# Cutting the low-part subtract of a table in two, with a compare between the halves

## The edit

From the third duo on, the low part of each table is made in two steps, first chunks 0 to 3 and then chunks 4 to 7 (512 columns each). Before, the first table's subtract stood behind compare 3 and the second table's behind compare 6. Now the first table's halves stand behind compares 3 and 4, the second's behind compares 5 and 6. The waits are made ahead of the first half, and the signal that the low part is ready is given by the second. This concerns the low parts of tables 5 to 13, nine tables; the lists of the first two duos are as they were.

```diff
-LOWS = [{3: (0,)}, {3: (1, 2), 5: (3,), 6: (4,)}]
-LOWS += [{3: range(DUO_AT[j + 1], DUO_AT[j + 1] + 1), 6: range(DUO_AT[j + 1] + 1, DUO_AT[j + 2])}
-         for j in range(2, DUOS - 1)] + [{}]
+ALL = slice(0, HOT_CHUNKS)
+LOWER, UPPER = slice(0, HOT_CHUNKS // 2), slice(HOT_CHUNKS // 2, HOT_CHUNKS)
+LOWS = [{3: [(0, ALL)]}, {3: [(1, ALL), (2, ALL)], 5: [(3, ALL)], 6: [(4, ALL)]}]
+for j in range(2, DUOS - 1):
+    at = {}
+    for n, i in enumerate(range(DUO_AT[j + 1], DUO_AT[j + 2])):
+        at[3 + 2 * n] = [(i, LOWER)]
+        at[4 + 2 * n] = [(i, UPPER)]
+    LOWS.append(at)
+LOWS.append({})
...
-            def split_low(i):
-                dve.wait_ge(high_ready, i + 1)
-                if i >= 4:
-                    dve.wait_ge(duo_done, duo_of(i - 4) + 1)
-                nc.vector.tensor_tensor(low[i % 4][:], whole[i % WHOLES][:], high[i % 4][:].bitcast(F32), ALU.subtract
-                                        ).then_inc(low_ready, 1)
+            def split_low(i, chunks):
+                if chunks is not UPPER:
+                    dve.wait_ge(high_ready, i + 1)
+                    if i >= 4:
+                        dve.wait_ge(duo_done, duo_of(i - 4) + 1)
+                done = nc.vector.tensor_tensor(low[i % 4][:, chunks, :], whole[i % WHOLES][:, chunks, :],
+                                               high[i % 4][:, chunks, :].bitcast(F32), ALU.subtract)
+                if chunks is not LOWER:
+                    done.then_inc(low_ready, 1)
...
-                    for i in LOWS[j].get(c, ()):
-                        split_low(i)
+                    for i, chunks in LOWS[j].get(c, ()):
+                        split_low(i, chunks)
```

## The program it belongs to

```python
e = jnp.stack([tbl_0[ids[:, 0]], ..., tbl_31[ids[:, 31]]], axis=1)   # 512 samples x 32 tables x 128
dot = jnp.einsum('bnd,bmd->bnm', e, e)
z = dot[:, iu, ju]                                                   # 496 pairs of tables, iu < ju
h = jnp.concatenate([z, dense_ctx], axis=1)                          # 512 columns
h = jnp.maximum(h @ W_top1 + b_top1, 0.0)
h = jnp.maximum(h @ W_top2 + b_top2, 0.0)
y = h @ W_top3
```

## Baseline

| | |
|---|---|
| median of 3 runs | 123.85 us (122.95 to 124.66) |
| profiled execution, its own time | 123.2 us |
| span of the profiled execution | 121.4 us |
| TensorE matmul busy | 111.1 us (92%) |
| VectorE busy | 90.9 us (75%) |
| ScalarE busy | 87.3 us (72%) |
| low subtract (L342), 14 times | 17.0 us in all, 1217 ns each |
| share of the chain that ended last | PE 80%, ACT 8%, DMA 5% |

### One profiled run, no edit

The page is one execution under the profiler, slowest core; times in us unless marked ns, Lnnn a source line. Parts: engine busy times, 40 slices in busy tenths (PEclk is TensorE's granted clock), DMA queues, the critical chain, the costliest instruction groups (busy, mean ns, idle before and its releaser), DMA issues.

```text
span 121.4 us, 3882 instructions
## 1 busy us (share of the span) xinstructions
PE 111.1 (92%) x1606; PEld 94.5 (78%) x1606; DVE 90.9 (75%) x216; ACT 87.3 (72%) x210; POOL 77.6 (64%) x78
## 2 busy tenths in 40 slices
PE   4939998999999999999999899999999979797993
PEld 4926765778888888888897798989798859696990
DVE  3077979999999997979906699994999498729001
ACT  4055997395895979979596889866998599368322
POOL 2777788868777787778777677777767774000000
PEclk9997799999999999999999999999999999999999
DMA  2899967896979879699412122221212122000000
GB/s 65 255 396 396 324 189 279 212 381 151 313 258 259 338 177 297 124 225 367 117 43 69 45 69 50 57 57 49 69 45 65 51 62 59 0 5 0 0 0 1
DMA packets 8035, 17.96 MB, mean 148 GB/s; under 512 B 3153, under 2 KB 3921, under 8 KB 7890
## 3 DMA queue, kind: packets, MB, share of 16 engines
q1 hardware_dynamic: 5282, 12.93, 32.4%
q0 software_dynamic: 2304, 4.72, 14.7%
q10 hardware_dynamic: 432, 0.07, 0.3%
HBM read 17.45 MB, written 0.00 MB: 144 GB/s over the span
## 4 chain that ended last, share of the span: by engine, by line
PE 80%; ACT 8%; DMA 5%; issue 3%; DVE 2%; SPq 1%; DVEq 0%; ACTq 0%
PE hidden_ps L561 23%; PE gram_ps L561 17%; PE gram_ps L618 10%; PE hidden_ps L630 10%; PE turned L544 7%; ACT pairs L469 5%; DMA whole<-hot_tables_dram 5%; PE turned L630 3%; PE hidden_ps L602 2%; PE hidden_ps L647 2%; PE gram_ps L602 2%; PE gram_ps L696 1%; PE hidden_ps L654 1%; PE hidden_ps L526 1%; DVE one_hot L335 1%
## 5 line engine op out<-in xcount | busy, mean ns | idle before, releaser
L296 POOL DMA_INDIRECT rows<-table_dram,row_idx x72 | 76.9, 1068 | 23.5 <-issue 21.3
L335 DVE TENSOR_SCALAR one_hot<-hot_id,numbers_sb 128x1024 fp32r<-128x1024 int32 (+1 forms) x56 | 35.3, 685 | 4.5 <-DMA hot_id<-hot_ids_dram 3.0
L371 DVE COPY_PREDICATED pairs<-behind_sb,gram_ps 32x64 f32<-32x64 int32 x128 | 28.8, 225 | 9.1 <-ACT pairs L469 7.4
L469 ACT COPY pairs<-gram_ps 32x64 f32<-32x64 f32 x128 | 26.0, 203 | 6.6 <-PE gram_ps L618 4.8
L411 ACT CAST high<-whole 128x1024 fp32r<-128x1024 f32 x14 | 14.3, 1049 | 13.3 <-DMA whole<-hot_tables_dram 6.2
L342 DVE TENSOR_TENSOR low<-whole,high 128x1024 fp32r<-128x1024 f32 x14 | 17.0, 1217 | 2.2 <-ACT high L411 2.1
L561 PE MATMUL hidden_ps<-one_hot,high 128*128 128x512 f32 x49 | 16.4, 415 | 2.0 <-ACT high L411 2.0
L561 PE MATMUL hidden_ps<-one_hot,low 128*128 128x512 f32 x49 | 16.4, 416 | 0.1
L618 PE MATMUL gram_ps<-emb_t 128*32 128x32 f32 x1024 | 13.8, 199 | 2.2 <-ACT emb_t L312 1.0
L618 PEld LDWEIGHTS gram_ps<-emb_t 128*32 128x32 f32 x1024 | 11.5, 109 | 5.0 <-issue 3.2
L561 PE MATMUL gram_ps<-one_hot,high 128*128 128x512 f32 x42 | 12.8, 397 | 0.5 <-DVE one_hot L335 0.5
(11 more groups left out here) (66 smaller groups left out, 122.9 us busy)
## 6 DMA issues: line engine op xcount, KB each, us to landing
whole<-hot_tables_dram SPq DMA_DIRECT2D x14, 512.0 KB, 5.8
hot_id<-hot_ids_dram SPq DMA_DIRECT2D x6, 512.0 KB, 4.6
rows<-table_dram,row_idx POOLq DMA_INDIRECT x72, 3.6
w_sb<-w_dram SPq DMA_DIRECT2D x1, 1024.0 KB, 7.1
hot_id<-hot_ids_dram SPq DMA_DIRECT2D x2, 256.0 KB, 4.7
w_sb<-w_dram SPq DMA_DIRECT2D x1, 512.0 KB, 9.1
parts_sb<-spread_high SPq DMA_DIRECT2D x4, 32.0 KB
parts_sb<-spread_low SPq DMA_DIRECT2D x4, 32.0 KB
```

The source lines that it names most:

```text
L296: pool.indirect_dma_start(rows[:, place * GATHERS + k, :], None, table, bass.IndirectOffsetOnAxis(row_idx[:, u * GATHERS + k:u * GATHERS + ...
L335: nc.vector.tensor_scalar(one_hot_of(j, c, n), hot_id[j % 2][:, 0:n], numbers_sb[:, c:c + 1], None, ALU.is_equal).then_inc(one_hot_ready, 1)
L371: last = nc.vector.copy_predicated(dst, mask.broadcast_to([QUAD, CHUNKS, GROUPS]), src)
L469: last = nc.scalar.copy(dst, src)
```

## Forecast, written ahead of the run

TensorE was taken to bound the look-up; up to 0.1 us won at chunk 4, 0 to 0.3 lost at chunk 6 and 0 to 0.2 next duo gave about +0.2 on 123.85: 124.0 us, 8 in 10 between 123.2 and 125.1.

## On the chip

New time over old: 1.0072, so slower.

The changed kernel took 124.37 us (median of 20 runs, 123.84 to 124.89), the kernel before 123.55 us (20 runs, 122.64 to 124.66). The ratio is 1.0072 with a 95% interval of 1.0056 to 1.0088: slower by 0.8 us by the medians and 0.9 us by the ratio. Run a second time beside other kernels it took 124.62 us against 123.50 us (ratio 1.0105, 1.0056 to 1.0153).

What follows compares the result with a forecast made beforehand.

Steps and rivals of the forecast that it cites:

- TensorE sets the time in the look-up, VectorE only has to be in time: Look-up: each duo is one unbroken TensorE piece of 7.26 to 7.65 us; VectorE only needs each one-hot chunk ready.
- Chunk 6 comes at 28.9 us, 0 to 0.3 us late in the third duo: Third duo: a half subtract ahead moves chunk 6 from 28.14 to 28.9 us, 0 to 0.3 us late for TensorE.
- won at chunk 4: Third duo: chunk 4, nearly late before, comes about 0.6 us earlier, which wins up to 0.1 us.
- 0 to 0.2 us more in the next duo: Duo after the third: 0 to 0.2 us late; afterwards VectorE gains 0.3 us a duo and the delay stops.
- A cut costs 0.1 us, VectorE needs 7.4 us a duo: Look-up: halving a subtract adds an estimated 0.1 us; VectorE needs about 7.4 us a duo instead of 7.16.
- The rival of a VectorE that never catches up: Look-up: each cut costs 0.23 us, VectorE needs 7.62 us a duo, each duo waits some 0.3 us: 125.3 us.
- The other rival, 123.6 us by a gain at chunk 4 alone: Third duo: only the earlier chunk 4 counts, giving 123.6 us; no separate chance stated.
- The loads of the tables come later, but this is hidden: Duos: first low part and the load reusing its buffer end 0.7 us later, hidden because rounding waits for TensorE.
- Nothing behind 61 us changes: Behind the look-up: the change was claimed to alter nothing there.

## Looking back

### Why the prediction held in its range and was wrong in its size

The forecast was 124.0 us, +0.2 us, "within 2%", range 123.2 to 125.1. The measurement is 124.37 us, some +0.9 us by the ratio. The side was right, and the size was four times too small. That the level came out within 0.4 us is in part luck: the forecast was added to 123.85 us, the median of three runs, and 20 runs of the kernel before gave 123.55 us.

**The main cause.** Most of the loss lies behind the look-up, where no instruction was changed, and it comes from the halves that stand between the compares of the duos behind the third. With all halves kept but none ahead of compare 6 of the third duo, so that TensorE didn't wait there, the kernel still took 124.30 us against 123.50 (ratio 1.0060, 1.0022 to 1.0098); with halves in the third duo alone it took 123.66 us against 123.61 (1.0016, 0.9979 to 1.0052); with all the halves but no compare between the two of a table 123.59 us against 123.61 (0.9971, 0.9926 to 1.0015), so it is their place and not the cutting. It needs the gathers that GpSimd issues at the same time: with the second half of them left out, the changed kernel took 122.33 us and the kernel before 122.46 us (six executions each, a difference known to some 0.6 us). In the traces it shows as ScalarE's wait for the first block of pair products, 1.71 to 1.72 us instead of 1.14, and as 61.2 us from the look-up's end to the end instead of 60.5.

**"TensorE sets the time in the look-up, VectorE only has to be in time."** Right. Putting a whole subtract ahead of compare 6 made the look-up 1.37 us longer and the kernel 1.41 us slower (four executions, interval 0.7 to 2.3 us).

**"Chunk 6 comes at 28.9 us, 0 to 0.3 us late in the third duo."** Right. Its compare ended at 29.16 us in a trace that ran 0.26 us late from before that place, so at 28.90 us on the old scale. TensorE waited 0.3 us. The duo became 0.34 us longer: the matmuls right behind the wait took 0.1 us more than the steady beat, and 0.1 us was won at chunk 4, as forecast. This accounts for 0.35 us of the look-up, less than half of the loss.

**"0 to 0.2 us more in the next duo."** Nothing in the change (7.28 against 7.26 us): a TensorE already 0.34 us late gave VectorE that margin. Where the third duo was kept in time, the fourth lost instead: it took 7.34 us with the third duo's subtracts whole, and 7.47 us with halves there but none ahead of compare 6.

**"A cut costs 0.1 us, VectorE needs 7.4 us a duo."** Right as to the cut. In the change VectorE took 7.24 us for the third duo and 7.18 for the fourth, against 7.02 and 7.03 before: 0.08 to 0.11 us a cut. Side by side, two halves took 1.20 us to the next compare and a whole subtract 1.13. The forecast's 7.16 us for a duo before is in no row, and with 7.4 it put both sums 0.1 to 0.2 us too high. With the halves back to back the cuts cost nothing (123.59 against 123.61 us). The rival of a VectorE that never catches up did not happen. The other rival, 123.6 us by a gain at chunk 4 alone, doesn't follow from its own number: 123.85 less the 0.1 us named is 123.75.

**"The loads of the tables come later, but this is hidden."** No duo behind the third grew by more than 0.02 us in the change, so this held.

**"Nothing behind 61 us changes."** This is the step that failed. The sum carried the delay of the look-up to the end as a pure shift. But the gathers run beside it at a pace of their own, and that pace depends on the order of VectorE's work: GpSimd spent 76.9 us on the 72 gathers before and 74.5 us in the change. So the new order moved them against TensorE. Before, VectorE's share of the pair work ended at 75.45 us, and TensorE came out of its filler matmuls at 75.60 us to use it: no slack to speak of. So the 0.57 us by which ScalarE got its first block later went straight into the chain, which now runs over ScalarE and VectorE there, and 0.2 us were added further on. The sum had this term at nothing; the runs show it as the larger part of the loss.

**What stays open.** It is shown that the first pair-product block reaches ScalarE later beside gathers (0.54 us wait without them, 1.12 to 1.72 us with them), and that the long wait goes with halves between the compares of the later duos. Why the gathers so moved cost 0.57 us more is not shown. Their beat alone doesn't decide it: with the two halves of each table side by side a gather started 0.86 us behind the look-up, and the wait was 1.40 us. Nor does the wait alone decide the time behind the look-up: in that same trace it was 60.1 us, 0.4 us less than before, though the wait was 0.26 us longer. There the first layer began 14.89 us behind the look-up (14.67 before), and when it came round the second time the lag was as good as gone (27.08 against 27.04 us); in the change it had grown from 0.53 to 0.80 us. Why the one caught up and the other didn't is not shown.

### What to carry to other kernels

A reordering on an engine with little slack (here 7.02 us of work in duos of 7.3 to 7.65 us) is judged by each deadline in the order, not by the engine's sum: here one compare moved 0.76 us later (28.14 to 28.90 us) against a margin of some 0.46 us, and TensorE waited for the other 0.3 us. Before saying "nothing behind this point changes", list what runs there on a clock of its own (here gathers issued by GpSimd) and look whether the first step behind has slack. And when a late piece is found in a trace, price it against the timed difference before calling it the cause: here the obvious 0.3 us wait was under half of the loss.

### What the runs showed of the hardware

- A block of 128 small matmuls (32 columns each) is slower beside gathers. From its first matmul to the transposes behind it, it took 1.79 us in the kernel before and 1.77 in the change, but 1.22 us with the late gathers left out. In the kernel before itself it is recorded with 1.87 us while gathers run and with 1.29 us at 106.46 us, when they are over.
- The signal of the block can come later still. The transposes behind it start 5.82 us behind the look-up before and 5.80 in the change, but ScalarE, which waits for the block, starts 5.96 and 6.53 us behind the look-up. The ends of matmuls are modelled, so the trace doesn't say where these 0.57 us go.
- GpSimd issued gathers every 1.25 us where VectorE made no compares, and every 1.32 to 1.87 us in the last full duo of the kernel before. Each gather took it 0.94 us behind the look-up, 0.94 to 1.25 us (mostly 1.02 to 1.05) beside compares alone, and 1.49 to 1.57 us where it began some 0.7 us ahead of a whole subtract's end. The Trainium skill, SBUF — State Buffer, section "SBUF: two separate sides", says that a vector operation in a two-port mode shuts GpSimd out of a shared pair of ports, so that it can't write the descriptors of a DMA that it issues. The trace agrees only in direction: the issue is slower beside VectorE's work, but most where a whole subtract is under way, and no run shows which of these operations use two ports. The same section says that a transfer can't be slowed by an engine's work, nor the work by a transfer; the slower block and the late signal above are costs of the gathers that it doesn't name.
- The long wait came out at 1.71 or 1.72 us in four traces of three kernels, though their look-ups ended at points 0.3 us apart.
